# Both layer norms of the last stage applied on VectorE instead of ScalarE, with new orders

## What was changed

The step `shift` goes. The step `normal`, which applies the norm, moves from ACT to DVE and becomes one operation for each graph with two per-partition operands: subtract the mean, multiply by rstd. Both layer norms of the last stage change this way. All rows of `C_ORDER` have new numbers; five of them are shown.

```diff
@@ C_ORDER @@
...
-    "gather0": "0 1060 2245 3430 4615 5800 6985 8295 9629 11053 12363 14575 16664 18980 21288 23295",
...
-    "shift": "1995 3445 4404 6255 7960 10431 11799 13169 15406 16973 19289 20142 22909 24446 26855 28563",
...
-    "xn": "2019 3469 4540 6288 8254 10983 11868 13808 16141 17172 19313 21183 23553 26077 28316 30960",
...
-    "up0": "7377 9777 12236 14492 16799 19176 21555 23932 26379 28686 30973 33350 35727 38060 40138 41903",
...
-    "store": "9858 12761 15097 17485 19833 22254 24582 26963 29408 31785 34162 36539 38614 40701 42454 43886",
...
+    "gather0": "0 1060 2245 3430 4615 5800 6985 9426 12158 15027 17764 20262 22760 25258 27756 30254",
...
+    "xn": "1995 3445 4561 6575 8363 11235 13683 16181 18679 21177 23675 26173 28671 31169 33667 36165",
...
+    "up0": "7325 9563 11775 14111 16643 19132 21630 24128 26626 29124 31622 34120 36618 38878 40934 42695",
...
+    "store": "10056 12426 14819 17305 19803 22301 24799 27297 29795 32293 34791 37289 39436 41485 43246 44678",
...
@@ -1252,9 +1250,9 @@
         S = stages(sem, """
-            closed x2_first x2 stats halves moments var rstd shift xn xnt_ps xnt xnt_high xnt_low wh_ps wh src score_ps scaled score neg_max
+            closed x2_first x2 stats halves moments var rstd xn xnt_ps xnt xnt_high xnt_low wh_ps wh src score_ps scaled score neg_max
...
-            gru_ps x3 stats1 halves1 moments1 var1 rstd1 shift1 xn1 xnt1_ps xnt1 xnt_high1 xnt_low1 logit_ps logit max eq key index hot
+            gru_ps x3 stats1 halves1 moments1 var1 rstd1 xn1 xnt1_ps xnt1 xnt_high1 xnt_low1 logit_ps logit max eq key index hot
...
@@ -1400,14 +1398,17 @@
 
                 return step
 
-            def shift(n):
-                _, _, mom, _, rstd, shift = moments_of[n]
+            def normal(n):
+                _, _, mom, _, rstd = moments_of[n]
+                to, turned = (xn1, "hot_ps") if n else (xn, "xnt_ps")
 
                 def step(g):
                     finished(dve, S["rstd" + n], g)
-                    vacated(dve, S["xn" + n], g, 3)
-                    nc.vector.scalar_tensor_tensor(shift[g % 3][:], mom[g % 3][:, 0], -1.0, rstd[g % 3][:], ALU.mult,
-                                                   ALU.mult).then_inc(S["shift" + n], 1)
+                    vacated(dve, S[turned], g, 2)
+                    for t in range(GT):
+                        last = nc.vector.tensor_scalar(to[g % 2][:, t, :], X[:, GT * g + t, :], mom[g % 3][:, 0, t:t + 1],
+                                                       rstd[g % 3][:, t:t + 1], ALU.subtract, ALU.mult)
+                    last.then_inc(S["xn" + n], 1)
 
                 return step
 
@@ -1554,7 +1555,7 @@
             in_turn(C_ORDER, {
                 "close": close, "src": take_src, "add_picks0": add_picks(0), "add_picks1": add_picks(1),
                 **{n + s: make(s) for s in ("", "1")
-                   for n, make in (("stats", stats), ("halves", halves), ("moments", moments), ("var", var), ("shift", shift))},
+                   for n, make in (("stats", stats), ("halves", halves), ("moments", moments), ("var", var), ("xn", normal))},
                 "round_xnt": round_xnt, "rest_xnt": rest_xnt, "round_xnt1": round_xnt1, "rest_xnt1": rest_xnt1,
                 "take_score": take_score, "top_score": top_score, "invert": invert, "rest_mixed": rest_mixed, "reset": reset,
                 "add_input": add_input, "take_gap": take_gap, "keep": keep, "end_cell": end_cell, "add_cell": add_cell,
@@ -1563,20 +1564,6 @@
 
         @block.scalar
         def _(act):
-            def normal(n):
-                _, _, _, _, rstd, shift = moments_of[n]
-                to, turned = (xn1, "hot_ps") if n else (xn, "xnt_ps")
-
-                def step(g):
-                    finished(act, S["shift" + n], g)
-                    vacated(act, S[turned], g, 2)
-                    for t in range(GT):
-                        last = nc.scalar.activation(to[g % 2][:, t, :], X[:, GT * g + t, :], ACT.Identity, bias=shift[g % 3][:, t:t + 1],
-                                                    scale=rstd[g % 3][:, t:t + 1])
-                    last.then_inc(S["xn" + n], 1)
-
-                return step
-
...
@@ -1684,7 +1671,7 @@
             nc.scalar.copy(row_b2[:], raw_b2[:]).then_inc(back_high, 1)
 
             in_turn(C_ORDER, {
-                "xn": normal(""), "xn1": normal("1"), "take_xnt": take_xnt, "take_wh": take_wh, "scale": scale, "exponents": exponents,
+                "take_xnt": take_xnt, "take_wh": take_wh, "scale": scale, "exponents": exponents,
                 "divide": divide, "take_prob_t": take_prob_t, "take_hn": take_hn, "take_mixed": take_mixed, "tanh_r": tanh_r, "tanh_z": tanh_z,
                 "tanh_new": tanh_new, "take_xnt1": take_xnt1, "take_hot": take_hot, **{f"relu{c}": relu(c) for c in range(C1)},
                 "relu_out": relu_out})
```

More of the change, by code:

```diff
@@ L1240, in phase_c @@
             moments_of[n] = (sb("stats" + n, 2, [P, GT, 6]), sb("half" + n, 2, [P, 2, GT]), sb("mom" + n, 3, [P, 2, GT]),
-                             sb("var" + n, 2, [P, GT]), sb("rstd" + n, 3, [P, GT]), sb("shift" + n, 3, [P, GT]))
+                             sb("var" + n, 2, [P, GT]), sb("rstd" + n, 3, [P, GT]))
         xn, xn1 = sb("xn", 2, [P, GT, P]), sb("xn1", 2, [P, GT, P])
@@ L1324, in power @@
             def power(n):
-                _, _, _, var, rstd, _ = moments_of[n]
+                _, _, _, var, rstd = moments_of[n]
                 def step(g):
```

## The program it belongs to

```python
def _layernorm(x, axis=-1, eps=1e-05):
    m = jnp.mean(x, axis=axis, keepdims=True)
    v = jnp.var(x, axis=axis, keepdims=True)
    return (x - m) / jnp.sqrt(v + eps)

x = x + _L0_gnn_ref(_layernorm(x, axis=-1), adj, L0_gnn_W, L0_gnn_a)      # graph attention
x = x + _L0_ffn_ref(_layernorm(x, axis=-1), ...)                          # 8 experts, top 2, and a shared one
x = x + _L1_gnn_ref(adj, _layernorm(x, axis=-1), ...)                     # graph attention, then a GRU cell
x = x + _L1_ffn_ref(_layernorm(x, axis=-1), ...)                          # 32 small experts, top 1
```

## The kernel as it stood

| | before |
|---|---|
| time, median of 3 runs | 1075.51 us (1074.42 to 1079.5) |
| profiled execution, its own time | 1074.27 us |
| its span | 1072.5 us |
| PE busy | 893.7 us (83%) |
| DVE busy | 781.6 us (73%) |
| ACT busy | 662.6 us (62%) |
| POOL busy | 380.0 us (35%) |
| mean granted clock of PE | 0.925 |

### One profiled run, no edit

The page is one execution under the profiler, slowest core; times in us unless marked ns, Lnnn a source line. Parts: engine busy times, 40 slices in busy tenths (PEclk is TensorE's granted clock), DMA queues, the critical chain, the costliest instruction groups (busy, mean ns, idle before and its releaser), DMA issues. The chain is left out here.

```text
span 1072.5 us, 15121 instructions
## 1 busy us (share of the span) xinstructions
PE 893.7 (83%) x4562; PEld 722.1 (67%) x4562; DVE 781.6 (73%) x2183; ACT 662.6 (62%) x1454; POOL 380.0 (35%) x377
## 2 busy tenths in 40 slices
PE   5798873899649999999999326899999999999997
PEld 4677762677437777777777215687887888777775
DVE  6887963999528777777677356788888887776663
ACT  3886972467426666666666326677776767766642
POOL 2224874677721111111111367777434421000000
PEclk9887975899869999999999758799999999999999
DMA  8983511111413666666666421212111100000000
GB/s 293 321 322 107 199 42 32 39 48 47 160 61 133 221 229 217 211 226 234 213 205 223 138 80 55 57 48 60 55 40 40 44 26 11 10 11 11 21 10 20
DMA packets 68754, 121.16 MB, mean 113 GB/s; under 512 B 9537, under 2 KB 42881, under 8 KB 63681
## 3 DMA queue, kind: packets, MB, share of 16 engines
q1 hardware_dynamic: 54096, 61.12, 17.1%
q0 software_dynamic: 13808, 57.69, 16.3%
q10 hardware_dynamic: 768, 1.38, 0.4%
HBM read 78.74 MB, written 41.42 MB: 112 GB/s over the span
## 5 line engine op out<-in xcount | busy, mean ns | idle before, releaser
L1142 DVE TENSOR_TENSOR r_h_l<-r_hidden,r_h_h 128x512 fp32r<-128x512 f32 x220 | 152.4, 696 | 11.1 <-ACT r_h_h L1081 4.1
L1316 POOL DMA_INDIRECT c_pick<-routed_rows,slot x128 | 131.0, 1024 | 71.0 <-DVE X L1352 35.4
L390 POOL DMA_INDIRECT sorted_rows<-rows,index x128 | 133.6, 1043 | 50.4 <-issue 37.2
L1075 ACT ACTIVATE r_hidden<-r_ps_h,r_bias 128x512 f32<-128x512 f32 x156 | 107.5, 689 | 61.2 <-PE r_ps_h L1010 55.1
L1661 ACT ACTIVATE c_hidden_h<-c_ps_u 128x512 fp32r<-128x512 f32 x128 | 75.9, 595 | 89.5 <-PE c_ps_d L1703 49.5
L1528 DVE SCALAR_TENSOR_TENSOR c_hidden_l<-c_ps_u,c_hidden_h 128x512 fp32r<-128x512 f32 x128 | 88.0, 688 | 54.4 <-ACT c_hidden_h L1661 53.8
L986 POOL DMA_INDIRECT r_w<-expert_rows,r_fetch x39 | 40.7, 1044 | 241.9 <-PE r_ps_y L1010 234.1
L1134 DVE CAST r_h_h<-r_hidden 128x512 fp32r<-128x512 f32 x204 | 88.6, 434 | 45.4 <-ACT r_hidden L1075 43.5
L1330 POOL TENSOR_TENSOR c_rstd<-c_var,nhalf 128x4 f32<-128x4 f32 x32 | 34.1, 1066 | 192.6 <-DVE c_var L1398 192.2
L1075 ACT ACTIVATE r_hidden<-r_ps_h,r_b1s 128x512 f32<-128x512 f32 x64 | 44.0, 690 | 38.9 <-PE r_ps_h L1010 24.8
L1008 PE MATMUL r_ps_h<-r_x_h,r_w 128*128 128x512 f32 x156 | 67.7, 434 | 0.0
(11 more groups left out here) (299 smaller groups left out, 2619.6 us busy)
## 6 DMA issues: line engine op xcount, KB each, us to landing
sorted_rows<-a_no_rows SPq DMA_DIRECT2D x16, 624.0 KB, 5.9
r_rows<-sorted_rows SPq DMA_DIRECT2D x39, 256.0 KB, 3.5
routed_rows<-r_y SPq DMA_DIRECT2D x39, 256.0 KB, 3.3
expert_rows<-a_parts SPq DMA_DIRECT2D x16, 512.0 KB, 4.2
a_x_new<-x SPq DMA_DIRECT2D x16, 256.0 KB, 3.5
a_adj<-adj SPq DMA_DIRECT2D x16, 256.0 KB, 5.5
a_raw<-L_ffn_Wp SPq DMA_DIRECT2D x16, 256.0 KB, 3.9
c_adj<-adj SPq DMA_DIRECT2D x16, 256.0 KB, 2.9
```

The lines of the kernel that those rows point to most:

```text
L390: pool.indirect_dma_start(self.sorted, bass.IndirectOffsetOnAxis(ap=self.index[:, k, b:b + 1], axis=0), self.rows[:, b, :], None).then_inc ...
L1075: nc.scalar.activation(hidden[k % NH][:], ps_h[k % NH][:], ACT.Gelu, bias=by).then_inc(gelu_done, 1)
L1142: nc.vector.tensor_tensor(h_l[k][:], hidden[(FC * n + c) % NH][:], h_h[k][:].bitcast(F32), ALU.subtract).then_inc(h_low, 1)
L1316: pool.indirect_dma_start(pick[g % 2][:, n, :], None, R.routed, bass.IndirectOffsetOnAxis(ap=R.slot[:, GT * g + t, n % K0:n % K0 + 1], axis=0)
```

## Forecast, written ahead of the run

TensorE was taken to bound the last stage at 24.1 us per group, with VectorE's queueing holding it up a little. 8.1 - 3.8 - 1.0 was given as +3.5 to +4.5 us, forecast 1080 us, range 1071 to 1087.

## On the chip

Faster: a run takes 1.4% less time than it did.

The kernel became faster: 1059.47 us median of 4 runs (1057.9 to 1061.2), against 1074.97 us for the kernel before in the same comparison (4 runs, 1069.4 to 1079.5). The ratio is 0.9859, 95% interval 0.9809 to 0.9908. Run again beside two experiments on another occasion, the changed kernel took 1061.55 us against 1072.89 us: ratio 0.9892, interval 0.981 to 0.9974. One of the 13 runs of the kernel before on that occasion, 1085.14 us, counts as slow and is left out of the ratios.

The account below looks back on a forecast made before the run.

Parts of the forecast that it names:

- the rival that the prediction named: Last stage: TensorE keeps 24.1 us per group, only earlier start and drain remain, 1075.5 - 4.8 gives 1070.7 us; no own chance.
- the term of +0.9 us for each of nine full steps: Last stage, group 3 to group 12: each step 0.9 us longer, not the tables' 1.2 us, 8.1 us in all.
- TensorE sets the pace at 24.1 us per group, and gains nothing from the change: Last stage, pipeline full: TensorE, busy 38.7 and 38.3 of 40 us, sets the pace; one group of four graphs takes 24.1 us.
- The order tables agree, 2377 before and 2498 after, so each step costs up to 1.2 us more: Last stage's order numbers, in hundredths of a microsecond: step 2377 becomes 2498, 1.2 us more, 10.9 us over nine steps.
- VectorE rises by 2.1 us per group and holds TensorE up a little: Last stage: eight norms raise VectorE from 20.9 to 23.0 us per group, 95% of 24.1 us; its queueing delays TensorE a little.
- ScalarE's relief brings little, mainly one hop: Last stage: ScalarE loses 3.3 us per group but does not bound the stage; mainly one hop between engines goes.
- The earlier start wins 3.8 us and the drain 1 us: Last stage: group 3's first eight-expert block starts 3.8 us earlier, and the drain at the end wins 1 us.
- Its terms for the plan: Order tables, last stage: nine steps cost 10.9 us, earlier start 3.8 us, drain 1 us; plan ends 7.9 us later.

## Looking back

### Why the prediction was wrong

The prediction was 1080 us (range 1071 to 1087), slower by some 4 us; the kernel became faster, 1059.47 us against 1074.97 us, and lies below even the 1070.7 us of the rival that the prediction named.

**The step that failed** is the term of +0.9 us for each of nine full steps, +8.1 us in all. It took TensorE's 24.1 us per group for a floor that the change could only raise. The nine steps measured -0.57 us each, -5.1 us in all (from 25.02 to 24.45 us), because the old period held a wait of about 1 us that the new order removes.

**The main cause of the measured outcome** is a wait of TensorE that the new order takes away. The old order put the first product of the expert sum (`down0`) straight behind the transposes of the expert output (`turn_y`). Both write the same PSUM bank, and between them VectorE must add the transposed result to `X`. In nine groups of the kernel before TensorE stood idle there for 9.0 us; in the same stretch of the kernel after it did not wait there. Two runs show that this is the cause. With nothing but the score products (which the new order puts into that gap) moved out of it again, the changed kernel went from 24.45 to 25.38 us per group, 8.4 us over nine groups. Its last stage, from the first gather to the end, went from 454.1 to 465.1 us, against 466.8 us in the kernel before, and the whole time was no longer told apart from that of the kernel before (ratio 1.0018, 0.9951 to 1.0084). With the wait taken from the old kernel (six other products put between `turn_y` and `down0`, and VectorE's addition numbered ahead of another step), and the norms left on ScalarE, the step fell from 25.02 to 24.06 us and the last stage from 466.8 to 457.4 us. The whole time was 1063.91 us, against 1061.55 us for the change itself on the same chip. The move of the norms alone, in the old order, cost 1.0% (1086.65 us).

The Trainium skill ("PSUM — Partial Sum Buffer", Engine vs sequencer instructions) says that VectorE's queue is strictly first in, first out and that matmuls start in program order. The traces agree: the products that stood behind `down0` did not fill the 0.87 us in front of it, and where VectorE's order had its score step, 1.1 us, ahead of the addition, the addition did not pass it (1.25 us of wait).

Point by point:

- **TensorE sets the pace at 24.1 us per group, and gains nothing from the change: wrong.** It was 96% busy, and I took that for full. The missing 4% was one wait of about 1 us per group, visible in the waits of the kernel before; the old kernel with that wait gone runs at 24.06 us. The period was also mis-sized. I read 24.1 us from a single pair of operations. Nine groups give 25.02 us. With 24.1 us as both the period and the floor, no gain was left to see.
- **The order tables agree, 2377 before and 2498 after, so each step costs up to 1.2 us more: wrong.** The real steps were 25.02 and 24.45 us. The tables are a plan, and the old one is a poor plan of this wait: it numbers `down0` of group 6 at 22090, ahead of the addition of group 5 at 22170, which that product has to wait for. A plan's length is worth what its model of the waits is worth. What I should have read from the tables is which steps stand next to each other.
- **VectorE rises by 2.1 us per group and holds TensorE up a little: right in the load.** The norm cost 0.28 us each, as forecast from the first stage, and over the nine steps VectorE was busy 19.9 us per group before and 22.1 us after. Moved alone in the old order, the norm raised the step from 25.02 to 25.84 us: it stood right in front of the addition that TensorE waits for, the longest wait grew to 2.3 us, and after two of the three longest waits the granted clock fell to its lower level for some 3 us (0.94 over each of the two steps), which is some 3 of the 7.4 us. In the changed kernel TensorE's products wait 2.0 us for the norm in eight groups, and the step is 0.39 us longer than that of the old kernel with its wait gone; but with the norm on ScalarE the new order's step was longer still (24.74 us), so it is not shown that the 0.39 us are the norm's. VectorE came to 90% busy (198.5/220), not 95%, since I had started from 20.9 us per group, read from two early windows, and not from the 19.9 us of the nine steps.
- **ScalarE's relief brings little, mainly one hop: near for the full steps, open for the fill.** With the new order and the norm on ScalarE, numbered earlier, the step was 24.74 us, near the changed kernel's 24.45 us; but group 0 ended 115.6 us after the first gather, against 106.2 and 106.9 us with the norm on VectorE.
- **The earlier start wins 3.8 us and the drain 1 us: right in sign.** The fill to group 2 won 6.8 us and the drain 0.8 us.

As a sum, the prediction had +8.1 - 3.8 - 1.0 us, which is +3.3 us and not the +3.5 to +4.5 us that it gave. Its terms for the plan do not add up either: 10.9 - 3.8 - 1.0 is 6.1 us, not 7.9, since the old table's nine steps are 23.6 us each and not 23.77. The traces have -5.1 (steps) - 6.8 (fill) - 0.8 (drain) = -12.7 us in the last stage. The wait by itself is worth -8.4 us of steps; why the changed kernel keeps only 5.1 us of that is not isolated.

Of the fill, the 3.7 us between groups 0 and 2 come with the order: with the new order and the norm on VectorE three traces have 48.3 us there, and with the old order and the norm on ScalarE three have 51.5 to 52.0 us; with the engines exchanged it is 49.0 and 49.1 us for the new order and 53.7 us for the old. The new order puts 303 products ahead of the end of group 0, where TensorE waits much, and 128 into the next step; the old one had 294 and 142. The 3.1 us up to group 0 are not clear of the scatter (106.2 to 108.7 against 108.0 to 110.3 us in the same traces). The new order with the norm on ScalarE lost some 9 us there: about half was longer idle time of TensorE, mostly waits for the norm, and half the same products at a lower granted clock (0.67 against 0.99 from 60 to 70 us after the first gather). Whether that is ScalarE or only a norm numbered too late is open.

### What to carry to other kernels

An engine that is 96% busy may still have its whole possible gain in the other 4%: look at the waits of the engine that sets the pace, and at how many there are per period, before calling its period a floor. Where one buffer is written, emptied by another engine and written again, put independent work of the first engine between the two writes, and let the emptying stand first in its engine's order; here that alone took 9.4 us off the last stage, of the 12.7 to 13.5 us that the whole change took off. When a change moves work and lays the order out anew, cost the two apart: here each alone made the kernel about 1% slower as first laid out, and the order alone, with the norm numbered earlier, left the whole time as it was.

### What the runs showed that was not expected

The time ahead of the last stage moves by itself: with the same code there, the first gather started between 602.1 and 610.1 us in nine traces. The kernel before ran from 1068.17 to 1078.61 us in twelve runs of one set. Differences of a few microseconds in the last stage are better read from marks inside it than from the whole time. A wait can also be followed by more lost time than its own: with the norm alone moved, waits of 2.1 and 2.3 us were each followed by some 3 us at the lower granted clock, in which TensorE's products stood 0.43 us apart instead of 0.23 us; a third wait, of 2.3 us, was not.
